# Three WKV units moved into the first stage's tail, and the scaling of quantised weights moved to ScalarE

### What is the reference?

```python
def bi_wkv(r, k, v, w, u, time_emb):         # here v is k
    tf = sigmoid(sum(time_emb, -1))
    decay = exp(-exp(w)) * (0.5 + 0.5 * tf)
    ek, ekv = exp(minimum(k, 30)), exp(minimum(k, 30)) * v
    nf, df = scan(a * decay + ekv), scan(b * decay + ek)                    # forward in time
    nb, db = scan(a * decay + ekv, reverse), scan(b * decay + ek, reverse)  # backward
    euk = exp(minimum(u + k, 30))
    num, den = nf + nb - ekv + euk * v, df + db - ek + euk
    return sigmoid(r) * (num / maximum(den, 1e-8)) * (0.8 + 0.2 * tf)

def weight_quant(w):                         # second layer's feed-forward network
    scale = 1 / clip(mean(abs(w)), 1e-5)
    return clip(round(w * scale), -1, 1) / scale

x = x + moe(bi_wkv(x, k, k, ...))            # 16 experts, top 2, and a shared expert
x = x + bitlinear_ffn(bi_wkv(x, k, k, ...))  # both weights pass weight_quant
```

### Which lines change?

Units 0, 1 and 2 of the second mixer are computed in the first stage's tail: DVE does one unit per pair of `hidden` calls, ACT its two exponentials, and SP loads three units of `k` once the routing is over. The routed stage does the other 13 units in its first 39 blocks, so blocks 39 to 46 have none. A piece of the quantised weights is scaled and rounded by ACT (`scaled`, part 0), bounded by one DVE operation (part 1), and turned into bfloat16 by ACT as before; ACT's wait for `rounded` moves from ahead of the tanh of part 2 to `ternary`.

```diff
+        EARLY = 3
+        def early_units(s, bufs, ps_d):
...
+            def exps1(act, u):
+                act.wait_ge(s["l1_clipped"], 2 * u + 1)
+                act.activation(ev[:, 1], ev[:, 1], ACT.Exp).then_inc(s["l1_exped"], 1)
+                act.wait_ge(s["l1_clipped"], 2 * u + 2)
+                act.activation(uv[:, 1], uv[:, 1], ACT.Exp).then_inc(s["l1_exped"], 1)
...
+            def scans1(dve, u):
...
+                for j in range(2):
+                    dve.tensor_tensor_scan(fw[:, j], held, ev[:, j], 0.0, ALU.mult, ALU.add).then_inc(s["l1_step"], 1)
+                for j in range(2):
+                    dve.tensor_tensor_scan(bw[:, j, ::-1], held, ev[:, j, ::-1], 0.0, ALU.mult, ALU.add).then_inc(s["l1_step"], 1)
...
+                    if b == B:
+                        sp.wait_ge(s["held"], 2)
+                        for u in range(EARLY):
+                            load_k1(sp, u)
...
                         for f in tiles_of(b, c):
+                            if b == B and f % 2:
+                                exps1(act, c)
                             tanh(b - 1, f)
...
-                        for f in tiles_of(b, c):
+                        if b == B and c < EARLY:
+                            clip1(dve, c)
+                            hidden(b - 1, 2 * c)
+                            scans1(dve, c)
+                            hidden(b - 1, 2 * c + 1)
+                            sums1(dve, c)
+                            ratio1(dve, c)
+                        for f in tiles_of(b, c) if b < B else ():
                             hidden(b - 1, f)
...
-                    if part == PER - 1:
-                        act.wait_ge(s["rounded"], u + 1)
                     act.wait_ge(s["up_done"], i + 2)
...
+                    if part == 0:
+                        scaled(u, p)
                     if part == PER - 1:
                         ternary(u, part_parity(p, part))
-                        exps(u + 1)
+                        if has_unit(u + 1):
+                            exps(u + 1)
+
+                def scaled(m, p):
+                    act.wait_ge(s[f"w_in{p}"], 8 * (m - p) + 16)
+                    act.activation(piece[p][:], piece[p][:], ACT.Copy, bias=ROUND, scale=winv1[:, ds(m)]).then_inc(s["scaled"], 1)
 
                 def ternary(m, p):
+                    act.wait_ge(s["rounded"], m + 1)
...
-                        dve.wait_ge(s[f"w_in{p}"], 8 * (u - p) + 16)
-                        dve.tensor_scalar(piece[p][:], piece[p][:], winv1[:, ds(u)], -1.0, ALU.mult, ALU.max).then_inc(s["scaled"], 1)
-                    if part == 2:
                         dve.wait_ge(s["scaled"], u + 1)
-                        dve.tensor_scalar(piece[p][:], piece[p][:], 1.0, ROUND, ALU.min, ALU.add).then_inc(s["rounded"], 1)
-                        if type(u) is not int or u < NUNIT - 1:
-                            clip(u + 1, 1 - p)
+                        dve.tensor_scalar(piece[p][:], piece[p][:], ROUND - 1.0, ROUND + 1.0, ALU.max, ALU.min).then_inc(s["rounded"], 1)
+                    if part == 2 and has_unit(u + 1):
+                        clip(u + 1, 1 - p)
```

More of the change, by code:

```diff
@@ L269, in wkv, with load_k1, clip1, sums1 @@
             return load, load_k, prep_dve, prep_act, prep_pool, mix_dve
+        EARLY = 3
+        decay1 = decay[:, 1].rearrange("p b c -> p (b c)")
+        out1 = unit_out[:].rearrange("p b c -> p (b c)")
+        u1 = unit_u[:].rearrange("p b c -> p (b c)")
+        def early_units(s, bufs, ps_d):
+            k_in, ev, uv, fw, bw = bufs[0], bufs[2][:, 0], bufs[3][:, 0], bufs[4], bufs[5]
+            def load_k1(sp, u):
+                if u >= 2:
+                    sp.wait_ge(s["l1_uv"], u - 1)
+                sp.dma_start(k_in[:, u % 2], kT[u // CK, u % CK]).then_inc(s[f"l1_k{u % 2}"], 16)
+            def exps1(act, u):
[3 more added lines that the diff above has]
+                act.activation(uv[:, 1], uv[:, 1], ACT.Exp).then_inc(s["l1_exped"], 1)
+            def clip1(dve, u):
+                dve.wait_ge(s[f"l1_k{u % 2}"], 16 * (u // 2 + 1))
+                wait(dve, s["l1_step"], 8 * (u - 1) + 6)
+                dve.tensor_scalar(ev[:, 1], k_in[:, u % 2], 30.0, None, ALU.min).then_inc(s["l1_clipped"], 1)
+                dve.tensor_scalar(uv[:, 1], k_in[:, u % 2], u1[:, u:u + 1], 30.0, ALU.add, ALU.min).then_inc(s["l1_clipped"], 1)
+            def scans1(dve, u):
+                held = ps_d[:, u:u + 1].to_broadcast([P, T])
+                dve.wait_ge(s["l1_exped"], 2 * u + 1)
+                dve.tensor_tensor(ev[:, 0], ev[:, 1], k_in[:, u % 2], ALU.mult).then_inc(s["l1_ev"], 1)
+                dve.wait_ge(s["l1_ev"], u + 1)
+                wait(dve, s["l1_ratio"], u)
+                for j in range(2):
+                    dve.tensor_tensor_scan(fw[:, j], held, ev[:, j], 0.0, ALU.mult, ALU.add).then_inc(s["l1_step"], 1)
+                for j in range(2):
+                    dve.tensor_tensor_scan(bw[:, j, ::-1], held, ev[:, j, ::-1], 0.0, ALU.mult, ALU.add).then_inc(s["l1_step"], 1)
+            def sums1(dve, u):
+                dve.wait_ge(s["l1_exped"], 2 * u + 2)
+                dve.tensor_tensor(uv[:, 0], uv[:, 1], k_in[:, u % 2], ALU.mult).then_inc(s["l1_uv"], 1)
+                dve.wait_ge(s["l1_step"], 8 * u + 4)
+                dve.scalar_tensor_tensor(out=fw[:, :, 0:T - 1], in0=bw[:, :, 1:T], scalar=decay1[:, u:u + 1],
+                                         in1=fw[:, :, 0:T - 1], op0=ALU.mult, op1=ALU.add).then_inc(s["l1_step"], 1)
+                dve.wait_ge(s["l1_uv"], u + 1)
+                dve.wait_ge(s["l1_step"], 8 * u + 5)
+                dve.tensor_tensor(fw[:], fw[:], uv, ALU.add).then_inc(s["l1_step"], 1)
+            def ratio1(dve, u):
+                dve.wait_ge(s["l1_step"], 8 * u + 6)
+                dve.tensor_scalar(fw[:, 1], fw[:, 1], 1e-8, None, ALU.max).then_inc(s["l1_step"], 1)
+                dve.wait_ge(s["l1_step"], 8 * u + 7)
+                dve.reciprocal(fw[:, 1], fw[:, 1]).then_inc(s["l1_step"], 1)
+                dve.wait_ge(s["l1_step"], 8 * u + 8)
+                dve.scalar_tensor_tensor(out=ratio[:, u], in0=fw[:, 0], scalar=out1[:, u:u + 1], in1=fw[:, 1],
+                                         op0=ALU.mult, op1=ALU.mult).then_inc(s["l1_ratio"], 1)
+            return load_k1, exps1, clip1, scans1, sums1, ratio1
@@ L286, in build @@
             mixed = bufs[-1]
+            load_k1, exps1, clip1, scans1, sums1, ratio1 = early_units(s, bufs, ps_d)
             (s13h, s13l, s2h, s2l), _ = place(A, [
@@ L609, in place_rows @@
                     step(dve.tensor_copy(winv[:], wmean[:].unsqueeze(2).to_broadcast([P, 2, NPIECE])))
+                    dve.wait_ge(s["x_lo"], NUNIT)
+                    dve.tensor_copy(ps_d[:], decay1).then_inc(s["held"], 1)
+                    dve.wait_ge(s["held"], 2)
                 dve.tensor_copy(ps_d[:], decay[:, 0].rearrange("p b c -> p (b c)")).then_inc(s["held"], 1)
@@ L749, in build @@
             block = st.enter_context(nc.Block())
-            decay1 = decay[:, 1].rearrange("p b c -> p (b c)")
-            out1 = unit_out[:].rearrange("p b c -> p (b c)")
-            u1 = unit_u[:].rearrange("p b c -> p (b c)")
             winv1 = winv[:].rearrange("p l n -> p (l n)")
@@ L756, in build, with has_unit @@
             assert PER * NUNIT >= NBLK > PER * (NUNIT - 1)
+            NV = NUNIT - EARLY
+            LOOPS = PER * NV // (2 * PER)
+            def has_unit(v):
+                return type(v) is not int or v < NV
             def rows(j):
@@ L766, in every_block @@
                     body(i, i % 2, i // PER, i % PER, held, i)
-                with eng.Fori(1, NBLK // R) as j:
+                with eng.Fori(1, LOOPS) as j:
                     held = {}
@@ L771, in every_block @@
                 held = {}
-                for i in range(R * (NBLK // R), NBLK):
+                for i in range(R * LOOPS, NBLK):
                     body(i, i % 2, i // PER, i % PER, held, i)
@@ L821, in k_load @@
                         sp.wait_ge(s["uv_ready"], u - 1)
-                    sp.dma_start(k_in[:, p], k_units[ds(u)].rearrange("a p t -> p (a t)")).then_inc(s[f"k_in{p}"], 16)
+                    sp.dma_start(k_in[:, p], k_units[ds(u + EARLY)].rearrange("a p t -> p (a t)")).then_inc(s[f"k_in{p}"], 16)
                 def piece_load(m, p, first):
@@ L840, in body @@
                         store(i - 3, 1 - p)
+                    if part == 0 and (type(u) is not int or u >= 1) and has_unit(u + 1):
+                        k_load(u + 1, (p + 1) % 2, False)
                     if part == 0 and (type(u) is not int or 1 <= u < NUNIT - 1):
-                        k_load(u + 1, (p + 1) % 2, False)
                         piece_load(u + 1, (p + 1) % 2, False)
@@ L965, in _ @@
                 evict(NBLK - 2, (NBLK - 2) % 2)
-                act.wait_ge(s["rounded"], NW)
                 ternary(NW - 1, (NW - 1) % 2)
@@ L998, in clip @@
```

(32 more changed lines are left out.)

### Where does the old version spend its time?

One profiled execution on the slowest core, in us unless ns is written; L12 is line 12 of the kernel. 1 busy time (PEld: TensorE's weight loads), 2 busy tenths in 40 slices (PEclk: granted clock), 3 DMA queues, 4 the chain that ended last, 5 costly groups with the idle time before them and its releaser, 6 DMA issues. The chain is left out here.

```text
span 1116.2 us, 15668 instructions
## 1 busy us (share of the span) xinstructions
PE 797.3 (71%) x3931; PEld 608.9 (55%) x3949; DVE 914.1 (82%) x979; ACT 523.1 (47%) x858; POOL 445.3 (40%) x352
## 2 busy tenths in 40 slices
PE   1018759778999569968967967988823677777764
PEld 1017538557676459857856856878712333333332
DVE  7999994996851199988979988999916999999885
ACT  3335443313211344454344434553304888888874
POOL 3863313403347561447065065452044444552210
PEclk9999879889999779988978988999956788898998
DMA  3326652320034754565454553663156344441111
GB/s 119 99 80 226 246 207 86 132 75 10 20 123 163 267 162 140 167 213 158 156 164 141 199 166 122 223 204 115 40 200 178 75 98 102 104 93 40 38 38 38
DMA packets 66218, 145.82 MB, mean 131 GB/s; under 512 B 7731, under 2 KB 7731, under 8 KB 65907
## 3 DMA queue, kind: packets, MB, share of 16 engines
q1 hardware_dynamic: 56438, 120.02, 32.2%
q0 software_dynamic: 9728, 25.17, 8.9%
HBM read 103.75 MB, written 41.42 MB: 130 GB/s over the span
## 5 line engine op out<-in xcount | busy, mean ns | idle before, releaser
L868 POOL TENSOR_TENSOR wul<-rawu,wuh 128x704 f32 (+1 forms) x64 | 111.9, 1778 | 168.8 <-ACT wuh L909 168.8
L1102 PE MATMUL ps<-wuh,ah 128*128 x376 | 135.5, 360 | 41.6 <-POOL wul L868 37.0
L1102 PE MATMUL ps<-wul,ah 128*128 x376 | 128.6, 342 | 0.0
L1102 PE MATMUL ps<-wuh,al 128*128 x376 | 128.4, 341 | 0.0
L1432 PE MATMUL ps_i<-wq,xqT 128*128 128x512 bf16 x254 | 80.3, 487 | 36.3 <-DVE pre L1379 34.8
L1102 PEld LDWEIGHTS ps<-wuh,ah 128*128 128x128 f32 x376 | 77.1, 205 | 50.7 <-issue 50.5
L934 ACT ACTIVATE gatev<-ps 128x352 f32<-128x352 f32 x47 | 21.8, 464 | 158.7 <-DVE piece L1029 87.5
L872 POOL TENSOR_TENSOR wdl<-rawd,wdh 128x512 f32 (+3 forms) x48 | 66.6, 1414 | 44.9 <-ACT wdh L915 44.9
L662 PE MATMUL ps_u<-xh,s13h 128*128 128x512 f32 (+1 forms) x192 | 79.3, 413 | 0.0
L662 PE MATMUL ps_u<-xl,s13h 128*128 128x512 f32 (+1 forms) x192 | 77.8, 405 | 0.0
L1102 PEld LDWEIGHTS ps<-wul,ah 128*128 128x128 f32 x376 | 77.8, 207 | 0.0
(11 more groups left out here) (222 smaller groups left out, 2397.6 us busy)
## 6 DMA issues: line engine op xcount, KB each, us to landing
rawu<-w SPq DMA_DIRECT2D x64, 352.0 KB, 3.5
rows_in<-xslots SPq DMA_DIRECT2D x47, 256.0 KB, 2.9
yslots<-y_sb SPq DMA_DIRECT2D x47, 256.0 KB, 2.5
xslots<-zero SPq DMA_DIRECT2D x9, 1280.0 KB, 7.7
k_in<-kT SPq DMA_DIRECT2D x32, 256.0 KB, 2.9
raw<-wp SPq DMA_DIRECT2D x16, 512.0 KB, 4.8
rawd<-w SPq DMA_DIRECT2D x32, 256.0 KB, 2.9
piece<-wp SPq DMA_DIRECT2D x16, 512.0 KB, 3.8
```

The lines of the kernel that those rows point to most:

```text
L868: pool.tensor_tensor(buffer(wul, n, j), rawu[:, j], f32(buffer(wuh, n, j)), ALU.subtract).then_inc(s["pool_lo"], 1)
L1102: last = pe.matmul(ps[:, p, 0:F], l_[:, p, c], r_, start=(c == 0 and k == 0), stop=(c == CK - 1 and k == 2))
```

### How long did it take before?

| what | before |
|---|---|
| time, median of 3 runs (lowest to highest) | 1117.34 us (1117.11 to 1117.55) |
| the profiled execution: its time, its span | 1117.92 us, 1116.2 us |
| busy over the span: PE, DVE, ACT, POOL | 797.3, 914.1, 523.1, 445.3 us |
| routing ends on DVE | 319.1 us |
| first DVE instruction of the routed stage | 373.3 us |
| last DVE instruction of the routed stage ends | 818.0 us |
| WKV operations of one unit on DVE, 776.4 to 796.3 us | 0.68 + 2.33 + 2.31 + 1.27 + 0.68 + 1.22 + 0.43 + 0.42 + 0.48 + 3.34 + 0.74 = 13.90 us |

### What was predicted before the run?

The prediction took PE to set the pace in the first stage's tail, and PE and DVE both to be full in the routed stage. Its terms, 18 - 8 - 5 = +5, were rounded down to 1120 us, between 1105 and 1133 us.

### Faster or slower?

The kernel now needs 0.91% more time.

The changed kernel takes 1128.49 us (median of 6 runs, 1124.37 to 1131.18), the kernel before 1117.44 us beside it: the ratio is 1.0091, 95% interval [1.0069, 1.0113], so it is slower by about 0.9%.

A forecast was written before the change was run, and what follows sets the result against it.

The forecast's parts named there:

- the side: Whole kernel: slower 0.48, faster by over 0.2% 0.35, within 0.2% 0.17.
- The price of the tail: First stage's tail: DVE's units bring the last hidden tile some 14 us later, moving the whole stage; +18 us in all.
- the clock term: First stage's output tiles: PE, now with gaps, may run them at a lower clock; included in the +18 us.
- That little is gained while PE is full: Routed stage: PE 20.80 and DVE 20.83 us busy out of 21, so taking work from DVE alone gains little.
- The gain at the stage's end: Routed stage's end: with no unit there, PE's 3.14 us wait for bl and slow finish give a gain of 8 us.
- 5 us from the piece operations: Routed stage: DVE drops one of two piece operations per unit, much delay falling on the next; 5 us over 13 units.
- The forecast's way to the other side: Piece stalls, 40 us, disappear, giving 15 us or more; PE keeps its tail clock; near 1107 us; faster had 0.35.

### Why was the prediction right on the side and the cause, and wrong in one term?

**The outcome and its cause.** The kernel was forecast to become slower, 1120 us between 1105 and 1133 us; it took 1128.49 us against 1117.44 us. The main cause is the order of DVE's instructions in the first stage's tail. The units stand ahead of the hidden tiles in DVE's program, and PE, POOL and the twelve last scatters wait for these tiles. DVE ran without idle time in the program's order, so the last hidden tile came 46.4 us after the routing's end instead of 32.2 us. With the hidden tiles put first and the same three units in the gaps and behind them, the tile came after 32.2 us again, and the kernel took 1110.85 us, ratio 0.9942 [0.9910, 0.9974], against 1.0091 [1.0069, 1.0113] for the change as made: 1.5%, some 17 us, for the order. (That kernel also has a second operand buffer and ACT's exponentials in an earlier place, which the order needs.)

**The price of the tail: right, with the clock term at half its size.** It was forecast as 14 us for the last hidden tile and 4 us more for output tiles at a lower clock, 18 us in all. The routed stage began 17.5 us later (390.7 against 373.3 us): 14.2 us from the later hidden tile, 2.0 us behind it, and 1.2 us because the routing, which the change does not touch, ended later in that execution. The granted clock was 0.81 between the last hidden tile and the stage's end, where it had been 1.00, after PE had idled 4.23 and 5.75 us. Two paths lead from the last hidden tile to the stage's end. On the first, the last output tile came 3.2 us later behind it: 0.9 us because GpSimd's subtraction took longer, and 2.3 us in the output tiles, at the lower clock. On the second, the scatters behind that subtraction came 1.7 us later. Rows of GpSimd, two from before and two from the changed kernel:

```profile
352.00 1.27 POOL L392 TENSOR_TENSOR hl<-hf,hh 64x512 fp32r<-64x512 f32 x1 [0.28 <-ACT hh L467]
353.43 0.98 POOL L412 DMA_INDIRECT xslots<-tok,slot  x1 [0.16 <-issue]
...
367.48 2.18 POOL L457 TENSOR_TENSOR hl<-hf,hh 64x512 fp32r<-64x512 f32 x1 [5.22 <-ACT hh L532]
369.82 1.78 POOL L477 DMA_INDIRECT xslots<-tok,slot  x1 [0.16 <-issue]
```

In the changed kernel both stood beside the closing operations of the last unit on DVE, which the forecast did not price. Before, the stage began 5.9 us after the start of the last scatter, and so it did with the pieces changed alone, with one unit in the tail and with the hidden tiles first; in the changed kernel it was 6.2 us. So the output tiles ended last there, by some 0.3 us only: at full clock the scatters alone would still have cost most of the 2.0 us. That 17.5 us came so near to 18 us is in part luck.

**That little is gained while PE is full: right.** Three units of 13.90 us left the routed stage, yet the stage became only 8.2 us shorter (439.3 against 447.5 us). The reason is PE's pace. ACT has one tanh per block. Its rows three blocks apart, first the changed kernel without a unit, then the kernel before with a unit in them:

```profile
783.98 0.47 ACT L1012 ACTIVATE gatev<-ps 128x352 f32<-128x352 f32 x1 [2.21 <-PE ps L1184]
...
804.08 0.47 ACT L1012 ACTIVATE gatev<-ps 128x352 f32<-128x352 f32 x1 [2.21 <-PE ps L1184]
...
775.12 0.47 ACT L934 ACTIVATE gatev<-ps 128x352 f32<-128x352 f32 x1 [0.32 <-PE ps L1102]
...
795.66 0.47 ACT L934 ACTIVATE gatev<-ps 128x352 f32<-128x352 f32 x1 [1.21 <-PE ps L1102]
```

Three blocks take 20.10 us without a unit and 20.54 us with one: PE sets that pace, and 13.90 us of DVE work make a difference of 0.4 us. Of the 8.2 us, 5.8 us were won at the stage's end and 2.2 us in the three blocks beside GpSimd's last subtractions of expert weights (tanh of block 39 to that of block 42: 20.1 us, before 22.3 us). With the three units left out altogether the kernel took 1111.97 us, ratio 0.9953 [0.9936, 0.9971]: a gain of 5 to 6 us for 41.7 us of DVE work.

**The gain at the stage's end: right in kind, 8 us forecast, 5.8 us measured there.** Before, PE had waited 3.14 us for DVE's `bl` and then ran the last output products slowly. Rows of PE before, one ahead of that wait and two behind it:

```profile
803.91 0.39 PE L1115 MATMUL ps_o<-wdh,bl 96*128 x1
...
808.02 0.63 PE L1115 MATMUL ps_o<-wdl,bh 128*128 x1
808.45 0.63 PE L1115 MATMUL ps_o<-wdh,bl 128*128 x1
```

Those behind the wait start 0.43 us apart, where the changed kernel's start 0.23 to 0.24 us apart (820.68, 820.92). That is the lower of the two clock levels, 1.2 GHz, against 2.4 GHz; the mean granted clock over this end was 0.69 before and 1.00 after. The last two groups of nine products took 4.0 and 3.8 us before and 2.2 and 2.3 us after, 3.3 us in all; the wait itself went from 3.14 to 0.93 us. So the larger part of the 5.8 us is the clock. Not all of it comes from the missing unit: with the piece operations changed alone and every unit in place, 2.8 us were won at this end in the profiled execution. The Trainium skill ("TensorE: Matmul & The Clock Gate", section "HAM oscillation — how this bites in real kernels") describes a kernel whose PE starts again at half clock after each wait for data; the trace agrees here, with 0.43 against 0.23 us. That the wait made the clock fall was not tested. With the pieces changed alone PE waited 2.42 us at this place and then ran slowly too, and in the four kernels without a unit there it waited no more than 1.52 us and kept its clock. But with the three units left out the clock also fell for some eight products of the first stage's output tiles (355.9 to 358.9 us), behind waits of at most 0.7 us. One unit in the tail instead of three won this end in full as well (10.5 us) and ended even, 1116.59 us, ratio 0.9995 [0.9978, 1.0012], since it delayed the last hidden tile by 2.9 us only.

**The step that failed: 5 us from the piece operations.** It was said that DVE's dropped operation saves 0.7 us in each of 13 units (the pieces stayed in all 16) and part of the stalls, of which much falls on the next operation. With the piece operations changed alone the kernel took 1116.68 us, ratio 0.9997 [0.9981, 1.0013], and the routed stage reached block 46's tanh no sooner. All of the stall fell on the next operation: 13.3 us of it went with the dropped one, and the 16 clips of `k` behind it took 15.3 us more. The 10.9 us of undisturbed time that did leave DVE bought nothing measurable either. Nor did ACT's wait for that operation ahead of the tanh, 87.5 us in all before: it went, and ACT waited 95.3 us for PE's `ps` instead of 56.0 us. The stalls stand beside GpSimd's subtractions of the expert weights, and a DVE operation there can be held for most of their run. Changed kernel, timeline of both engines:

```profile
611.07 6.66 POOL L948 TENSOR_TENSOR wul<-rawu,wuh 128x704 f32 x4
613.05 8.21 DVE L1108 SCALAR_TENSOR_TENSOR fw<-bw,decay,fw 128x1022 f32<-128x1022 f32 x1
617.70 4.68 POOL L952 TENSOR_TENSOR wdl<-rawd,wdh 128x512 f32 x3
621.19 1.75 DVE L1112 TENSOR_SCALAR piece<-piece 128x1024 f32<-128x1024 f32 x1
```

The same DVE operation takes 1.27 us when GpSimd is idle. Dropping one operation does not drop the stall: the longest rounding operation of before was 6.47 us, and the longest clip behind it, which had a mean of 465 ns, is 6.35 us now, with a mean of 1596 ns. The Trainium skill ("GPSIMD Engine Reference", section "8. Key points") says that GpSimd shares its SBUF interfaces with VectorE and contends with VectorE instructions that have two SBUF inputs or run in a two-port mode; the trace agrees for the operation of 8.21 us, which reads `bw` and `fw` from SBUF, and for the scans, which read one operand from PSUM, and the reciprocal, which has one input: they keep 1.2 and 3.34 us throughout. In which mode the stalled clip ran, no row shows.

**The sum.** Without the 5 us the forecast's own terms make 18 - 8 = +10 us, and it was rounded further down, to 1120 us, because the clock term looked weak. The forecast's way to the other side took 40 us for the stalls in the piece operations; that is their whole busy time (24.2 and 16.8 us), of which about 23 us is undisturbed work. Measured: +11.05 us by the medians; the profiled execution has +8.6 us of span, 17.5 in the tail less 8.2 in the routed stage, and the rest within a microsecond. The runs of the changed kernel spread over 7 us, and what sets that spread stays open.

### What carries over to other kernels?

Work moved into an engine's idle time is cheap only if it also stands behind, in program order, what other engines wait for there: count the single gaps (4.03 us here), not their sum, and put the waited-for instructions first. Even then the stage ended some 2 us later here, with later scatters on GpSimd beside it. Before work is taken off an engine that is 99% busy, look whether another is just as full at the same pace; here the gain sat in the stage's last 16 us and in three blocks beside GpSimd's last subtractions. A stall beside another engine's work is not removed with the instruction that shows it: look which instruction would stand in its place.

### What was not expected?

At the end of the routed stage a single wait of PE for DVE, 3.14 us, was followed by a lower clock that cost as much again: the last two groups of nine output products took 7.8 us instead of 4.5 us, 3.3 us more. GpSimd was slower beside DVE too: in the first stage's tail its last subtraction took 2.18 us instead of 1.27 us, and the scatter behind it 1.78 us instead of 0.98 us. And DVE's stall beside GpSimd moved whole: 13.3 us of it lay on the dropped operation, and the clips behind it took 15.3 us more in a run in which nothing but the piece operations had changed.
